# Column scalars, another tile and an earlier table load in the first layers of a four-layer fused kernel

## What was changed

Three things. The two one-column steps of the whole-sequence norms (X_SQUARE, NORM_VAR) use `tensor_scalar`, with one tensor operand and two column scalars, in place of `scalar_tensor_tensor`, with two tensor operands and one column scalar. The last normalisation writes its tile `z` over `x1` in place of `y`, so the wait for the previous turn's `x3` moves from ScalarE's Y stage to VectorE's X1 stage. And ScalarE runs a silu on a two-column spare tile ahead of the wait of the first silu of each sequence.

```diff
-    z = [tile[:, :, :] for tile in y]
     x2 = xs = xb
-    x1 = per_lane("a_x1", [P, TC, D])
+    z = x1 = per_lane("a_x1", [P, TC, D])
...
+        def silu_table():
+            act.activation(t["spare"][:, :], t["halves"][:, :], ACT.Silu)
...
                 j = 0 if st_ == SILU0 else 1
+                if b == 0 and j == 0:
+                    act.wait_ge(start.fills, 2)
+                if j == 0:
+                    silu_table()
                 wait_apart(act, s[f"v{j}"], n)
                 silu(l, b, f"s{j}")
             elif st_ == Y:
                 act.wait_ge(s["y_mm"], n)
-                if i:
-                    act.wait_ge(s["x3"], n - LANES_A)
...
-                dve.scalar_tensor_tensor(st[l][:, j, 1:2], st[l][:, j, 0:1], st[l][:, j, 0:1],
-                                         st[l][:, j, 1:2], ALU.mult, ALU.add).then_inc(s[f"in{j}"], 1)
+                dve.tensor_scalar(st[l][:, j, 1:2], st[l][:, j, 0:1], st[l][:, j, 0:1], st[l][:, j, 1:2],
+                                  ALU.mult, ALU.add).then_inc(s[f"in{j}"], 1)
...
-                dve.scalar_tensor_tensor(st[l][:, j, 4:5], st[l][:, j, 2:3], st[l][:, j, 2:3], st[l][:, j, 3:4],
-                                         ALU.mult, ALU.subtract).then_inc(own[l], 1)
+                dve.tensor_scalar(st[l][:, j, 4:5], st[l][:, j, 2:3], st[l][:, j, 2:3], st[l][:, j, 3:4],
+                                  ALU.mult, ALU.subtract).then_inc(own[l], 1)
...
             elif st_ == X1:
                 dve.wait_ge(s["out0_mm"], n)
+                if i:
+                    dve.wait_ge(s["x3"], n - LANES_A)
                 dve.wait_ge(s["xb"], n)
                 dve.tensor_tensor(flat(x1[l]), bank(l, Z), flat(xb[l]), ALU.add).then_inc(s["x1"], 1)
```

More of the change, by code:

```diff
@@ L119, in build_program @@
             halves=sb("halves", [P, 2]),
+            spare=sb("spare", [P, 2]),
         )
```

## The program it belongs to

```python
out = silu(scale * layer_norm(x, gamma, beta) + shift)    # mean and variance over all of S x D
out = out @ W_in + b_in
out = silu(scale * layer_norm(out, gamma, beta) + shift)
x1 = out @ W_out + b_out + x
out = gelu(x1 @ w1 + b1) @ w2 + b2                        # one of three ways, one of them with a third product
x2 = layer_norm(x1 + out) * gamma + beta                  # over D
# then: x3 = layer_norm(x2) * (1 + ada_scale) + ada_shift, attention with a bias and a mask,
# a feed-forward layer, and a rotation of the features
```

## Where the time went without the edit

| | us |
|---|---|
| median of 3 runs | 875.78 (874.21 to 876.12) |
| the profiled execution | 875.08 |
| its span | 873.3 |
| PE busy | 785.2 (90%) |
| VectorE (DVE) busy | 666.9 (76%) |
| GpSimd (POOL) busy | 637.1 (73%) |
| ScalarE (ACT) busy | 582.3 (67%) |

### One profiled run, no edit

One profiled execution on the slowest core, in us unless ns is written; L12 is line 12 of the kernel. 1 busy time (PEld: TensorE's weight loads), 2 busy tenths in 40 slices (PEclk: granted clock), 3 DMA queues, 4 the chain that ended last, 5 costly groups with the idle time before them and its releaser, 6 DMA issues. The chain is left out here.

```text
span 873.3 us, 21646 instructions
## 1 busy us (share of the span) xinstructions
PE 785.2 (90%) x7349; PEld 679.5 (78%) x7349; DVE 666.9 (76%) x2218; ACT 582.3 (67%) x1250; POOL 637.1 (73%) x533
## 2 busy tenths in 40 slices
PE   5769879787977999999999999999994999999996
PEld 5558667666766788878788788878773999999996
DVE  2577997999889999999899799989884455555541
ACT  1146555545546888888898788888782676676661
POOL 1154667677777999999999999999951455666553
PEclk9999989988997999999999999999996999999999
DMA  8525111110113655565655466565600000000000
GB/s 272 174 87 164 50 49 26 50 26 26 26 49 97 209 183 180 193 196 168 203 158 185 161 197 195 167 200 167 194 2 0 2 24 24 24 24 24 24 25 24
DMA packets 90777, 92.85 MB, mean 106 GB/s; under 512 B 7532, under 2 KB 86292, under 8 KB 90548
## 3 DMA queue, kind: packets, MB, share of 16 engines
q1 hardware_dynamic: 88948, 88.41, 32.2%
q10 hardware_dynamic: 1728, 3.15, 1.4%
HBM read 87.32 MB, written 4.23 MB: 105 GB/s over the span
## 5 line engine op out<-in xcount | busy, mean ns | idle before, releaser
L1540 POOL TENSOR_TENSOR b_bias<-b_bias,b_mask_sum 128x1024 f32<-128x1024 f32 (+1 forms) x134 | 304.5, 2303 | 1.3
L1341 ACT ACTIVATE b_prob<-b_prob,b_lowest 128x256 f32<-128x256 f32 x512 | 227.7, 503 | 19.5 <-DVE b_lowest L1438 18.4
L1438 DVE CUSTOM_DVE_ANT_0 b_prob<-ps,b_bias 128x256 f32<-128x256 f32 x512 | 193.3, 418 | 24.8 <-PE ps L1235 16.0
L1250 PE MATMUL ps<-ident,b_prob 128*128 128x128 f32 x1024 | 142.9, 281 | 7.7 <-ACT b_prob L1341 4.4
L1250 PEld LDWEIGHTS ps<-ident,b_prob 128*128 128x128 f32 x1024 | 115.6, 144 | 22.8 <-issue 11.5
L1448 DVE COPY b_pT<-ps 128x512 f32<-128x512 f32 x128 | 87.3, 682 | 1.3 <-PE ps L1250 0.9
L1350 ACT ACTIVATE b_pT<-ps 128x512 f32<-128x512 f32 x128 | 75.5, 590 | 17.5 <-PE ps L1250 17.3
L526 PE MATMUL ps<-c_h_part,w_ff 128*128 128x256 f32 x256 | 73.8, 288 | 0.8 <-DVE c_h_part L1724 0.8
L528 PE MATMUL ps<-c_h_part,w_ff 128*128 128x256 f32 x256 | 72.9, 285 | 0.0
L527 PE MATMUL ps<-c_h_part,w_ff 128*128 128x256 f32 x256 | 72.8, 284 | 0.0
L526 PE MATMUL ps<-w_ff,c_act_part 128*128 128x256 f32 x256 | 72.6, 284 | 0.0
(11 more groups left out here) (195 smaller groups left out, 2127.4 us busy)
## 6 DMA issues: line engine op xcount, KB each, us to landing
b_bias<-in_fside_Bx16xSxS SPq DMA_DIRECT2D x64, 1024.0 KB, 5.4
x_lane<-in_x SPq DMA_DIRECT2D x16, 256.0 KB, 2.8
out<-c_rot SPq DMA_DIRECT2D x16, 256.0 KB, 2.1
a_ada<-ada_scratch ACTq DMA_DIRECT2D x12, 256.0 KB, 3.2
b_ff_raw<-in_ff SPq DMA_DIRECT2D x8, 256.0 KB, 5.9
rows<-in_rows SPq DMA_DIRECT2D x1, 1152.0 KB, 7.3
p_w<-in_L_cond_W SPq DMA_DIRECT2D x1, 1024.0 KB, 7.7
w_sr_w<-in_sr_w SPq DMA_DIRECT2D x2, 512.0 KB, 8.9
```

The lines of the kernel that those rows point to most:

```text
L1250: last = pe.transpose(ps[:, T_BANK + x % 2, j * P:(j + 1) * P], prob[:, x % NP_, j * P:(j + 1) * P], t["ident"][:, :])
L1341: act.activation(prob[:, r, j * S:(j + 1) * S], prob[:, r, j * S:(j + 1) * S], ACT.Exp, bias=lowest[:, r, j:j + 1], scale=-1.0).then_inc(e ...
L1438: dve.tensor_tensor_reduce(prob[:, r, j * S:(j + 1) * S], ps[:, S_BANK + e, j * S:(j + 1) * S], bias[y % BURSTS][:, 2 * e + j, :], -1.0, 3 ...
L1540: done = pool.tensor_tensor(part, part, mask_sum[b % LANES][:, c:c + 1, :].to_broadcast([P, n, S]), ALU.add)
```

## Measured

New time over old: 0.9924, so faster.

| | before | after |
|---|---|---|
| median, us | 875.0 (874.21 to 876.12, 4 runs) | 867.74 (867.3 to 871.11, 4 runs) |
| ratio | | 0.9924 (95% interval 0.9896 to 0.9953) |
| profiled execution / its span, us | 875.08 / 873.3 | 871.11 / 869.3 |

The account below looks back on a forecast made before the run. The prediction took VectorE to bound the first layers (busy 37.96 of 40 us), with fixed-length attention behind. Its terms summed as 875.8 - 11.3 + 3 - 1 = 866.5; it predicted 867 us, range 861 to 873.

Parts of the forecast that it names:

- VectorE bounds the first layers, and attention passes the gain on: First layers: VectorE busy 37.96 of 40 us; attention behind has fixed length, so time won moves everything after it forward.
- The small steps gain 11.3 us, of which 3 are given back: L879 and L889 stop waiting for GpSimd: 5.9 + 5.4 = 11.3 us; large two-tensor instructions give back some 3.
- Moving the wait for x3 is worth nothing to little: Wait moves from ScalarE's L803 (5.1 us idle) to X1, where it should have passed already: nothing to little.
- The early table load is worth 1 us: Silu table load ahead of the L906 wait: each silu starts over 1 us earlier, counted 1 us for all.
- The way to the other side: Waits pushed into L906 and L939, GpSimd delayed, x1 wait 0.3 us in 12 batches: about 879 us; slower 0.06.

## Review

### Why the prediction was right

**The main cause.** Two one-element VectorE steps per norm waited, inside the instruction, for large GpSimd instructions. Rewritten with one tensor and two column scalars they no longer wait: a constant 0.27 us each, where the old form took up to 1.3. That alone brought the kernel to a ratio of 0.9959 (interval 0.9941 to 0.9977; 3.6 us of some 876). Moving z from y to x1 as well gave 0.9937 (0.9917 to 0.9957), some 1.9 us more, though alone it brought nothing (0.9998). The intervals of the two overlap; it is the trace that shows this part: eleven sequences in the steady part of the first layers took 136.85 us with both and 140.23 with the steps alone, 3.4 us less. The table load makes up the rest (0.9914 for the whole change timed beside it, 0.9924 in the first comparison), with a share that isn't settled.

**VectorE bounds the first layers, and attention passes the gain on.** Right. VectorE was busy 38 of 40 us both before and after, and the last x3 of the first layers and the end of GpSimd's work for attention moved by 4.35 and 4.16 us in one profile of the kernel after, by 7.47 and 7.20 in another.

**The small steps gain 11.3 us, of which 3 are given back.** The mechanism was right and the first term too large. The forecast took the undisturbed old form (0.219 to 0.232 us) for the new one, but two column scalars cost 0.272 us: the steps went from 25.7 to 17.4 us, 8.3 less. What was given back was sized about right: 2.5 us with the steps alone changed, 2.7 and 4.2 in two profiles of the whole change. Most of the spread is in an instruction that the forecast didn't name, the two-column `tensor_scalar` of the token variance (6.4 us before; 7.0, 7.3 and 8.7 in these three). With the steps alone VectorE's busy time thus fell by 8.3 - 2.5 = 5.8 us, but 3.4 us of this came up again as a wait that the forecast didn't have (the next paragraph), and the kernel was 3.6 us faster. The forecast had 8.3 for this sum.

**Moving the wait for x3 is worth nothing to little.** This step failed. The forecast took it that the wait should have passed already at its new place, and that ScalarE's 5.1 us of waiting for x3 at the old place hardly mattered. With the old steps that is right: with z alone moved the kernel took 875.07 us against 876.3, a ratio of 0.9998 (0.9974 to 1.0023), and what VectorE won it lost again inside the old steps, which rose from 25.7 to 29.4 us. But the wait was hidden, not absent. Before the change VectorE stood only 1.0 us in front of the statistics of y, the old small steps having used up the time. With the steps rewritten and z still in y it stood there 4.4 us, for ScalarE's y, which waited for GpSimd's x3; moving z took that wait down to 0.9 us, 0.6 of it for y, and made the eleven sequences 3.4 us shorter. Each part hides what the other is worth, so they can't be judged one at a time from the profile before.

**The early table load is worth 1 us.** Not refuted, and not shown either: alone it brought 2 us with an interval from 0.3 to 4 us (ratio 0.9954 to 0.9997), on top of the other two parts 1.35 us between the medians, and no movement in the traces.

**The way to the other side.** It was that the freed instructions only push their waits into larger ones, and that the new wait of the x1 stage costs time. The waits did move into the large instructions, but only 1.0 us into the second pass and 0.9 us into the second token-wise pass. The new wait of the x1 stage for x3 was never the last one: in the profile VectorE's waits in front of x1 are all for TensorE's product.

That 867 us lay so near to 867.74 was in part luck. Two errors partly cancel: 4.7 us too much for the small steps (8.3 forecast, 3.6 measured), and some 2 to 3 too little for z and the table load together (1 forecast). The terms came to 9.3 us, the measured gain to 7.3.

### What to carry to other kernels

Look for tiny VectorE instructions whose mean is far above their median, and put their starts and ends beside GpSimd's: the same end time, again and again, is the sign that they wait inside the instruction, where no list of waits shows it. When such a wait is removed, follow the engine to its next input and ask who releases that one, because a dependency that never showed may stand right behind. A part that gains nothing alone has to be tried again together with the part that hid it.

### What the runs showed of the hardware

A `scalar_tensor_tensor` on one element per partition with two tensors in SBUF waited out a running GpSimd addition of 128 x 512 (1.18 us, ending 0.03 us after it); `tensor_scalar` with one tensor and two column scalars took at most 0.275 us in 64 instances, 36 of them wholly inside a GpSimd instruction of 128 x 512. The Trainium skill's "SBUF — State Buffer", section "SBUF: two separate sides", says that VectorE and GpSimd share a pair of ports as an exclusive lock, which a VectorE instruction needs for its whole length if it has two SBUF inputs (against a GpSimd instruction that reads SBUF) or runs in a two-port mode. The two forms agree with this, and the 36 instances show that column scalars don't count as such inputs.

The two-column `tensor_scalar` of the token variance has a median of 0.160 us, but took up to 0.865 us before and 1.182 us after, where it started at 138.98 us inside a GpSimd addition of 128 x 512 (138.88 us, 1.26 us long) and ended with it; the one-column `tensor_scalar` beside it never took more than 0.155 us. By the Trainium skill's section just named a single-tensor instruction would wait like this in a two-port mode; no run here tells that apart from another cause.

TensorE's clock moved single executions by as much as parts of this change. In the windows of the two profiles of the whole change, first the longer and then the shorter, the same product of sixteen matmuls starts at 240.24 and at 238.81 us:

```profile
234.00:240.00 6.00, 4.14 (x24) 3.14 (x23) 4.57 (x16) 4.99 (x9) 4.54 (x6) 1.00 0.07 10
240.00:246.00 6.00, 5.76 (x19) 4.77 (x20) 4.03 (x14) 0.34 (x1) 2.84 (x5) 0.72 0.51 169
```

```profile
232.00:238.00 6.00, 4.67 (x26) 3.34 (x24) 4.58 (x15) 5.30 (x9) 3.96 (x5) 1.00 0.00 1
238.00:244.00 6.00, 5.19 (x24) 4.48 (x24) 4.69 (x15) 1.82 (x5) 2.82 (x5) 1.00 0.54 178
```

The granted clock is 0.72 of full speed on average in the second stretch of the first profile: 0.50 from 241 to 244 us, which is 1.2 GHz, and 1.00 or 2.4 GHz from 245 us on. TensorE had been busy 4.14 of the six us before. In the other profile the clock is 1.00 throughout, after six us with 4.67 us of work. The product took 5.38 us with the low clock and 3.69 us without, and the lead over the kernel before fell from 6.14 us to 4.35 us at the next x3. Why the clock fell in the one and not in the other isn't shown.

The same happened in other profiles between the fifth x3 and the sixth. There one product of eight matmuls and the product of sixteen behind it took 1.97 and 3.62 us at full clock, in the longer profile of the whole change and in that of the kernel with z alone moved, and the gap between the two x3 was 14.01 and 14.69 us. In the kernel before, with the granted clock at 0.61 and 0.54 in the four us from 124 and from 128 us, they took 3.75 and 4.73 us, and the gap was 16.32 us. This is 1.63 of the 1.96 us by which its eleven sequences (145.29 us) stand above those of the kernel with z alone moved (143.33 us). The kernel with the steps alone (2.89 and 4.42 us), the steps with z, and the other profile of the whole change met it as well, with gaps of 15.13 to 15.14 us, and z with the table load met it with a gap of 14.98, so such times are to be compared only between profiles that are alike in this.
